# Step sizes from one combined weight, x loaded in two halves, and constant matmuls ahead of it, in a Mamba and windowed-attention kernel

## What was changed

x is loaded in two halves, each with its own semaphore; `centre` and the vectors are loaded from ScalarE's queue. TensorE multiplies a constant bf16 tile twelve times before the first deviations. `W_xproj[:, :8] @ W_dt` is formed on the chip as one 256 x 256 weight (two transposes, a copy, two matmuls, a copy), and the step sizes are matmuls of `u` with it; the rank-8 rows and their copy are gone. The bias `b_dt` comes as a bias of ScalarE's Abs and of a new Relu, written to PSUM in place, and VectorE adds instead of taking the maximum. The B and C rows are multiplied after both halves of the step sizes, and VectorE copies them between its two series. The accumulators of y are begun once the raw step sizes have been read (`up_free`), and not after `du`. GpSimd's scaling of the first layer's weights also waits for the second layer norm.

```diff
+WARM_UPS = 12
...
-        dtr = lnB[0:RANK + 1, :]
+        w_xT = lnB[0:RANK, 0:DI]
+        w_step = lnB[:, BANK:BANK + HALVES * DI].rearrange("p (a n) -> p a n", a=HALVES)
+        warm_tile = bc[:, 0:BANK // 2].bitcast(BF16)
...
-        norm_loads = [(centre[:], k_centre), (xT[:], x)]
-        mod_loads = [(vec_s[:], vecs), (wmod_s, wmod), (ident[:], k_ident)]
+        mod_loads = [(wmod_s, wmod), (ident[:], k_ident)]
+        x_in = [s["x0_in"], s["x1_in"]]
...
-            for dst, src in norm_loads:
-                sp.dma_start(dst, src).then_inc(s["x_in"], 16)
+            for ch in range(NC2):
+                sp.dma_start(xT[:, ch * BANK:(ch + 1) * BANK], x[:, ch * BANK:(ch + 1) * BANK]).then_inc(x_in[ch], 16)
...
-            deviations(lambda ch: chunk(xT, ch), [(s["x_in"], 16 * len(norm_loads))] * NC2)
+            pe.wait_ge(s["warm_up"], 1)
+            for k in range(WARM_UPS):
+                pe.matmul(ps[:, 7, :], warm_tile[:, 0:P], warm_tile, start=True, stop=True)
+            pe.wait_ge(s["centre_in"], 16)
+            deviations(lambda ch: chunk(xT, ch), [(x_in[ch], 16) for ch in range(NC2)])
             ln_variances(0)
             pe.wait_ge(s["silu_c"], 1)
+            pe.wait_ge(s["mod_in"], 16 * len(mod_loads))
...
+            pe.wait_ge(s["mamba_in"], 16 * len(mamba_loads))
+            for m in range(HALVES):
+                mm = pe.transpose(ps[0:RANK, 0, m * P:(m + 1) * P], w_x[:, m, 0:RANK], ident[:])
+            mm.then_inc(s["wxt_ps"], 1)
+
+            def step_weights():
+
+                pe.wait_ge(s["wxt_ok"], 1)
+                for m in range(HALVES):
+                    mm = pe.matmul(ps[:, 1, m * DI:(m + 1) * DI], w_xT[:, m * P:(m + 1) * P], w_dt[0:RANK, :],
+                                   start=True, stop=True, skip_group_check=True)
+                mm.then_inc(s["wstep_ps"], 1)
+
             pe.wait_ge(s["prep_ok"], 1)
             for ch in range(NC2):
                 pe.wait_ge(s["xn_ok"], ch + 1)
                 pe.matmul(ps[:, 2 + ch, :], w_in[:, P:DI], chunk(xn, ch, first=TAPS - 1), start=True, stop=True)\
                     .then_inc(s["xi_ps"], 1)
+                if ch == 0:
+                    step_weights()
+            pe.wait_ge(s["wstep_ok"], 1)
...
             pe.wait_ge(s["conv_ok"], 1)
-            for m in (1, 0):
-                pe.wait_ge(s["u_ok"], HALVES - m)
-                for ch in range(NC2):
-                    mm = pe.matmul(ps[0:RANK, 2 + ch, :], w_x[:, m, 0:RANK], chunk(u[:, m, :], ch),
-                                   start=(m == 1), stop=(m == 0), skip_group_check=True)
-            mm.then_inc(s["dtr_ps"], 1)
+            for m in range(HALVES):
+                for k in (1, 0):
+                    pe.wait_ge(s["u_ok"], HALVES - k)
+                    for ch in range(NC2):
+                        mm = pe.matmul(ps[:, 2 - 2 * m + ch, :], w_step[:, k, m * P:(m + 1) * P], chunk(u[:, k, :], ch),
+                                       start=(k == 1), stop=(k == 0), skip_group_check=True)
+                mm.then_inc(s["dt_ps"], 1)
 
             def bc_rows(ch):
 
                                    start=(m == 0), stop=(m == HALVES - 1))
                 mm.then_inc(s["bc_ps"], 1)
 
-            def step_rows(m):
-
-                for ch in range(NC2):
-                    mm = pe.matmul(ps[:, 2 - 2 * m + ch, :], w_dt[0:RANK + 1, m * P:(m + 1) * P], chunk(dtr, ch),
-                                   start=True, stop=True)
-                mm.then_inc(s["dt_ps"], 1)
-
             pe.wait_ge(s["ln_kept"], NC2 * 2)
-            bc_rows(0)
-            pe.wait_ge(s["dtr_ok"], 1)
-            step_rows(0)
-            bc_rows(1)
-            step_rows(1)
+            for ch in range(NC2):
+                bc_rows(ch)
...
-            pe.wait_ge(s["du_ok"], HALVES)
+            pe.wait_ge(s["up_free"], HALVES)
...
-            act.wait_ge(s["mod_in"], 16 * len(mod_loads))
+            act.dma_start(centre[:], k_centre).then_inc(s["centre_in"], 16)
+            act.dma_start(vec_s[:], vecs).then_inc(s["vecs_in"], 16)
+            act.wait_ge(s["vecs_in"], 16)
             act.activation(silu_c[:], at["c"], ACT.Silu).then_inc(s["silu_c"], 1)
...
+            act.wait_ge(s["wxt_ps"], 1)
+            act.copy(w_xT, ps[0:RANK, 0, 0:DI]).then_inc(s["wxt_ok"], 1)
+            act.wait_ge(s["wstep_ps"], 1)
+            act.copy(w_step.rearrange("p a n -> p (a n)"), ps[:, 1, 0:HALVES * DI]).then_inc(s["wstep_ok"], 1)
...
             for m in range(HALVES):
                 act.wait_ge(s["dt_ps"], m + 1)
-                act.activation(spY[:, m, :], banks(2 - 2 * m), ACT.Abs).then_inc(s["sp_abs"], 1)
+                act.activation(spY[:, m, :], banks(2 - 2 * m), ACT.Abs, bias=at["b_dt"][:, m:m + 1])\
+                    .then_inc(s["sp_abs"], 1)
                 act.wait_ge(s["sp_abs"], m + 1)
                 act.activation(spY[:, m, :], spY[:, m, :], ACT.Exp, scale=-1.0).then_inc(s["sp_y"], 1)
                 act.wait_ge(s["sp_y"], m + 1)
                 act.activation(spT[:, m, :], spY[:, m, :], ACT.Identity, scale=-0.25, bias=epsv[:, 4:5])\
                     .then_inc(s["sp_t"], 1)
+                act.activation(banks(2 - 2 * m), banks(2 - 2 * m), ACT.Relu, bias=at["b_dt"][:, m:m + 1])\
+                    .then_inc(s["sp_relu"], 1)
...
+            dve.memset(warm_tile, 1.0).then_inc(s["warm_up"], 1)
...
-            own.done(dve.memset(dtr, 1.0))
-            own.wait()
-            dve.wait_ge(s["dtr_ps"], 1)
-            dve.tensor_copy(dtr[0:RANK], banks(2, rows=slice(0, RANK))).then_inc(s["dtr_ok"], 1)
-
-            for ch in range(NC2):
-                dve.wait_ge(s["bc_ps"], ch + 1)
-                dve.tensor_copy(bc[:, ch * BANK:(ch + 1) * BANK], ps[:, 4 + ch, :]).then_inc(s["bc_ok"], 1)
-
             def series(m):
...
                 raw = banks(2 - 2 * m)
-                dve.scalar_tensor_tensor(delta_w[:, m, :], raw[:, 0:WARM], 0.0, t[:, 0:WARM], ALU.max, ALU.add)
-                own.done(dve.scalar_tensor_tensor(steps[:, m, WARM:], raw[:, WARM:], 0.0, t[:, WARM:], ALU.max, ALU.add))
-                if m == 0:
-                    own.wait()
-                    dve.sem_inc(s["up_free"], 1)
+                dve.wait_ge(s["sp_relu"], m + 1)
+                dve.tensor_tensor(delta_w[:, m, :], raw[:, 0:WARM], t[:, 0:WARM], ALU.add)
+                own.done(dve.tensor_tensor(steps[:, m, WARM:], raw[:, WARM:], t[:, WARM:], ALU.add))
+                own.wait()
+                dve.sem_inc(s["up_free"], 1)
 
...
-            for m in range(HALVES):
-                series(m)
+            series(0)
+            for ch in range(NC2):
+                dve.wait_ge(s["bc_ps"], ch + 1)
+                dve.tensor_copy(bc[:, ch * BANK:(ch + 1) * BANK], ps[:, 4 + ch, :]).then_inc(s["bc_ok"], 1)
+            series(1)
             for m in range(HALVES):
                 step_sizes(m)
-                if m:
-                    own.wait()
                 tails(m)
                 step_inputs(m)
...
             pool.wait_ge(weights_in[0], 16 * N_LOADS)
+            pool.wait_ge(s["xn_ok"], NC2)
             for a in range(2):
                 pool.tensor_copy(head_halves(w_rot[0])[:, :, a, :], head_halves(w_qkv[0])[:, :, 1 - a, :])\
                     .then_inc(weights_ok[0], 1)
...
-    shared["attn_W_dt"] = np.concatenate([a["L0_attn_W_dt"], a["L0_attn_b_dt"][None]], 0)
```

More of the change, by code:

```diff
@@ L153, in row_banks @@
     return (0, 1) if f == 1 and (ch == 0 or last) else (6, 7)
-VECS = {"ln_w": 1, "ln_b": 1, "c": 1, "flag": 1, "conv_b": HALVES, "D": HALVES, "qk": 4 * LAYERS,
+VECS = {"ln_w": 1, "ln_b": 1, "c": 1, "flag": 1, "conv_b": HALVES, "b_dt": HALVES, "D": HALVES, "qk": 4 * LAYERS,
         "ln_g": LAYERS, "ln_b2": LAYERS, "b2": LAYERS, "b1": 2 * FB * LAYERS}
@@ L305, in adaln_block @@
         fdev, fsq = lnB[:, 0:CW], lnB[:, BANK:BANK + CW]
-        names = """consts_in mod_in mamba_in attn_in silu_c mod_ps mod_sb consts_ok prep_ok a_ok
-            x_in ln_dev ln_sq ln_var_ps ln_eps ln_rstd ln_bc ln_kept hres_ok xn_ok xi_ps conv_ok xc_ps z_ps u_ok zs_ok
-            dtr_ps dtr_ok bc_ps bc_ok b_out c_out c_in dt_ps sp_abs sp_y sp_t sp_ok du_ok up_free up_acc
+        names = """consts_in centre_in x0_in x1_in vecs_in warm_up mod_in mamba_in attn_in silu_c mod_ps mod_sb consts_ok prep_ok a_ok
+            ln_dev ln_sq ln_var_ps ln_eps ln_rstd ln_bc ln_kept hres_ok xn_ok xi_ps conv_ok xc_ps z_ps u_ok zs_ok
+            wxt_ps wxt_ok wstep_ps wstep_ok bc_ps bc_ok b_out c_out c_in dt_ps sp_abs sp_y sp_t sp_relu sp_ok du_ok up_free up_acc
             ct_ps ct_ok dbu_ok dbp_ok tail_ok da_ok h_ok hc_ok y_acc ht_ps ht_ok yt_acc y_up silu_z gated gated_t back_ps gated_up
@@ L327, in adaln_block @@
                        (w_x, W_xproj.rearrange("(m p) n -> p m n", p=P)),
-                       (w_dt[0:RANK + 1], W_dt),
+                       (w_dt[0:RANK], W_dt),
```

(2 more changed lines are left out.)

## The computation

```python
x, z = split(layer_norm(modulated x) @ W_in)       # x: (4, 1024, 128), inner width 256, 64 states
u = silu(causal_conv4(x) + conv_b)
x_dbl = u @ W_xproj                                # 8 + 64 + 64 columns
dt_r, Bm, Cm = x_dbl[..., :8], x_dbl[..., 8:72], x_dbl[..., 72:]
delta = softplus(dt_r @ W_dt + b_dt)
h = h * exp(delta_t * A) + (delta_t * u_t) * B_t   # for each t, 256 x 64 states
y_t = sum over the states of h * C_t
out = residual + ((y + u * D) * silu(z)) @ W_out
# then: two layers of attention in windows of 64, and their feed-forward parts
```

## Where the time went without the edit

| | |
|---|---|
| time, median of 3 runs | 522.79 us (521.91 to 522.85) |
| the profiled execution | 522.4 us; span of its slowest core 520.5 us |
| spans of the 8 cores | 514.6 to 520.5 us |
| mean granted TensorE clock of the cores | 0.950 to 0.954 |
| busy share of the span | TensorE 78%, VectorE 82%, ScalarE 66%, GpSimd 66% |
| GpSimd from 100 to 200 us | busy 100.00 us |
| VectorE from 100 to 200 us | busy 99.14 us |

### One profiled run, no edit

The page is one execution under the profiler, slowest core; times in us unless marked ns, Lnnn a source line. Parts: engine busy times, 40 slices in busy tenths (PEclk is TensorE's granted clock), DMA queues, the critical chain, the costliest instruction groups (busy, mean ns, idle before and its releaser), DMA issues. The chain is left out here.

```text
span 520.5 us, 7128 instructions; the slowest of 8 cores (514.6 to 520.5 us)
## 1 busy us (share of the span) xinstructions
PE 408.2 (78%) x2110; PEld 252.4 (48%) x2110; DVE 426.8 (82%) x789; ACT 344.2 (66%) x590; POOL 344.2 (66%) x267
## 2 busy tenths in 40 slices
PE   5989339777777777777777777788997988998986
PEld 3733235444444444444444444446555966556863
DVE  1573989999999999999999999965677856587843
ACT  2105738888888888888888888871456843535831
POOL 1340079999999999999999999961542422352320
PEclk9979657999999999999999999998897999998999
DMA  8600643333333333333333333000630000030000
GB/s 226 172 1 19 236 162 135 127 122 121 122 122 123 122 121 123 122 123 121 122 122 123 123 124 126 31 2 0 223 81 2 1 1 0 3 81 1 1 1 23
DMA packets 15883, 46.97 MB, mean 90 GB/s; under 512 B 2275, under 2 KB 5014, under 8 KB 15462
## 3 DMA queue, kind: packets, MB, share of 16 engines
q1 hardware_dynamic: 15670, 46.20, 26.6%
q0 software_dynamic: 176, 0.33, 0.4%
HBM read 44.11 MB, written 0.57 MB: 86 GB/s over the span
## 5 line engine op out<-in xcount | busy, mean ns | idle before, releaser
L1402 POOL TENSOR_TENSOR arena<-arena 128x836 f32<-128x836 f32 x128 | 252.1, 2019 | 36.6 <-DVE arena L1101 36.6
L1143 DVE TENSOR_TENSOR_SCAN arena<-ps,arena 128x580 f32<-128x580 f32 x128 | 181.9, 1421 | 2.4
L822 ACT ACTIVATE ps<-arena 128x1024 f32<-128x1024 f32 x128 | 143.6, 1122 | 43.4 <-DVE arena L1143 32.3
L535 PE MATMUL ps<-ident,arena 128*128 128x128 f32 x512 | 82.1, 284 | 69.5 <-DVE arena L1143 53.5
L542 PE MATMUL ps<-arena,ident 128*128 128x512 f32 x256 | 132.8, 601 | 0.7 <-ACT arena L832 0.7
L535 PEld LDWEIGHTS ps<-ident,arena 128*128 128x128 f32 x512 | 55.1, 143 | 131.7 <-DVE arena L1143 105.2
L832 ACT ACTIVATE arena<-ps,arena 128x256 f32<-128x256 f32 x256 | 105.4, 463 | 2.0 <-PE ps L535 1.9
L1134 DVE SCALAR_TENSOR_TENSOR arena<-ps,arena 128x444 f32<-128x444 f32 x128 | 76.1, 595 | 0.6 <-DVE arena L1126 0.6
L1453 POOL TENSOR_TENSOR arena<-arena 128x512 f32<-128x512 f32 x18 | 18.7, 1041 | 38.5 <-DVE arena L1270 38.5
L542 PEld LDWEIGHTS ps<-arena,ident 128*128 128x128 f32 x256 | 39.2, 193 | 1.4 <-ACT arena L832 1.4
L549 PEld LDWEIGHTS ps<-arena,ident 128*128 128x128 f32 x128 | 24.4, 190 | 31.4 <-issue 24.0
(11 more groups left out here) (192 smaller groups left out, 570.2 us busy)
## 6 DMA issues: line engine op xcount, KB each, us to landing
arena<-b_rows SPq DMA_DIRECT2D x64, 512.0 KB, 3.7
arena<-c_rows SPq DMA_DIRECT2D x1, 2176.0 KB, 12.6
arena<-arena SPq DMA_DIRECT2D x4, 512.0 KB, 5.6
first_weights<-in_k_tables SPq DMA_DIRECT2D x1, 1280.0 KB
arena<-in_k_tables SPq DMA_DIRECT2D x1, 1280.0 KB
first_weights<-in_ffn_wqkv SPq DMA_DIRECT2D x1, 768.0 KB
arena<-in_ffn_wqkv SPq DMA_DIRECT2D x1, 768.0 KB
xT<-in_x SPq DMA_DIRECT2D x1, 512.0 KB, 5.1
```

The lines of the kernel that those rows point to most:

```text
L535: mm = pe.transpose(bank[:, b * DI + m * P:b * DI + (m + 1) * P], hst[G % STATES][:, m, tokens], ident[:])
L822: act.activation(decay(m), steps[:, m, :], ACT.Exp, scale=A[:, m, G:G + 1]).then_inc(s["da_ok"], 1)
L1143: dve.tensor_tensor_scan(hst[G % STATES][:, m, :], decay(m)[:, WARM:], dBu[G % 3][:, m, WARM:], start[:, G % 2, m:m + 1], ALU.mult, ALU.ad ...
L1402: pool.tensor_tensor(dBu[G % 3][:, m, EARLY:], du[:, m, EARLY:], B_row[G % ROWS_B][:, EARLY:], ALU.mult)\
```

## On the chip

About level: a run takes 0.32% less time than it did.

The changed kernel takes 521.12 us (median of 20 runs, 519.37 to 523.76) against 522.85 us before in the same rounds: the ratio is 0.9968, with a 95% interval of 0.9957 to 0.9979. It is faster by 0.3%, about 1.7 us, where 7.8 us had been forecast. 521.1 us lies above the stated range of 511 to 519 us. Some executions run some per cent longer, with a lower granted clock on the cores of a die; all times and ratios of this text leave them out.

The account below looks back on a forecast made before the run. One chain, from normalising x to the step inputs GpSimd waits for, was taken to bound the kernel. Terms -4.5 - 1.8 + 0.8 - 3.8 + 1.5 = -7.8 us gave 515.0 us, between 511.0 and 519.0.

Parts of the forecast that it names:

- The chain up to the step inputs: Normalise x twice, convolve, project to step sizes, softplus, step inputs `du`; claimed to bound the kernel, GpSimd waiting until 68.3 us.
- the front: Start through first layer norm: 1.5 us for deviations and earlier x, 3 us for variances, modulation and broadcasts; 4.5 us gained.
- the second norm: Second layer norm: tensor_scalar takes 1.55 us beside GpSimd's scaling, 0.55 alone; with GpSimd waiting and the next operation, 1.8 us gained.
- the new step sizes: Last convolution matmul to first step sizes: rank-8 copy and first B and C matmuls go, with hand-overs; 3.8 us gained.
- its end to the convolution on TensorE, with the combined weight: Between second norm and convolution: building the combined weight between the two projections costs 0.8 us.
- from there to GpSimd's first product: Behind the first step sizes: Relu passes and two B/C copies between the series make VectorE finish 1.5 us later.
- The contention: Second norm's 128x512 tensor_scalar: 0.55 us alone, 1.55 us while GpSimd scales tables; part of the 1.8 us gain.
- a microsecond off that chain should be one off the end: Loop start: GpSimd waits for the step inputs until 68.3 us, then is busy without a gap, so savings reach the end.
- The way out: No lasting faster TensorE level, and B and C reach GpSimd late: 524 us; chances 0.03 same, 0.04 slower.
- Earlier accumulators gain nothing: Accumulators of y begun earlier: no gain claimed, because GpSimd sets the loop's start.

Follow-up runs that it names:

- the front alone: Kernel before plus x in halves, constant matmuls, two loads from ScalarE's queue and GpSimd's wait for the second norm; step sizes as before: 517.0 us, ratio 0.9867.

## Review

### Why the prediction was wrong

**The direction was right, the size was not: a gain of 7.8 us was forecast and 1.7 us came.** Main cause: the first scan of the loop had to wait for a row of B that was still behind another transfer. On the slowest core of the changed kernel VectorE sat idle for 5.92 us, "<-DMA b_rows", before its third product, which stands ahead of the first scan. With that one transfer order turned round (rows of B first, then the 2.2 MB broadcast of C) the changed kernel took 516.4 us in place of 521.1, and the wait was gone on all eight cores.

**The chain up to the step inputs was read right in its mechanisms, and somewhat too large.** The prediction had added up what the front, the second norm and the new step sizes take off the path to the loop's first product on GpSimd: -7.8 us. On the slowest cores that product moved from 68.32 to 60.99 us, -7.3. That this is so close is in part luck, as the slowest core after is not the one that reaches the loop last: the latest core moved from 68.32 to 62.86 us, -5.5, and the average of the eight -5.2. Term by term, forecast and measured between the same instructions on the slowest cores:

| stretch | forecast | measured |
|---|---|---|
| up to the end of the first layer norm | -4.5 | -3.1 (20.71 to 17.60 us) |
| second layer norm | -1.8 | -1.4 (9.94 to 8.57 us long) |
| its end to the convolution on TensorE, with the combined weight | +0.8 | -0.2 |
| convolution to the first step sizes | -3.8 | -3.9 |
| from there to GpSimd's first product | +1.5 | +1.25 |

The front was over-sized. Up to the end of the first deviations 1.1 us were won (9.94 to 8.81 us) where 1.5 had been counted, and behind them 2.0 us where 3 had been. It had been counted as if the faster level of TensorE lasted through the first norm; it was lost again ahead of the broadcasts. The windows of the slowest core after (us, busy time of each engine, granted clock, DMA) show it:

```profile
5.50:9.00 3.50, 2.22 (x7) 0.74 (x7) 0.25 (x1) 0.69 (x2) 0.00 (x0) 1.00 0.86 245
9.00:12.40 3.40, 3.40 (x28) 3.40 (x28) 1.13 (x2) 1.13 (x3) 2.62 (x4) 0.84 0.92 257
12.40:16.00 3.60, 3.60 (x17) 3.54 (x18) 1.61 (x5) 0.00 (x0) 0.76 (x1) 0.50 1.02 275
```

The granted clock is 1.00 (2.4 GHz) up to 9 us and 0.50 (1.2 GHz) from 12.4 us, after a stretch in which TensorE did nothing but matmuls of one column. Its broadcasts in that last window took 3.76 us, no less than the 3.56 us before. The contention was right: the 128x512 tensor_scalar of the second norm went from 1.55 to 0.55 us once GpSimd no longer worked beside it. But only four of the eight cores of the kernel before had it (1.55 or 1.56 us; 0.55 on the others), and in the changed kernel GpSimd's weights landed after the norm on five cores, the slowest among them, so that the new wait decided on three only. The Trainium skill, SBUF — State Buffer, section "Who interferes with whom", says that a VectorE `tensor_scalar` in a mode that uses both port pairs and a GpSimd operation exclude each other on the shared pair, the second one blocked until the first is done; the trace agrees in kind, 1.0 us lost beside GpSimd products of 1.37 us.

**The step that failed is the first one: "a microsecond off that chain should be one off the end", because GpSimd waits for the step inputs and is then busy without a gap.** GpSimd was busy without a gap, but it did not set the end; VectorE did. From VectorE's first scan to its last it was 271.7 us on the slowest core of the kernel before, of the changed one and of each of the five other kernels that were run (and on 53 of their 56 cores together), whether the first scan came 3.05, 4.28 or 9.07 us after GpSimd's first product. What moves the end is the first scan, and the step inputs are only one of three things it waits for. The others are TensorE's accumulators and the third row of B, and in the changed kernel the row came last.

**The third row of B is where the gain went.** The change brought the step inputs 7.3 us forward on the slowest core, but the write-out of the rows of B only 2.8 us (49.86 to 47.04 us), since their matmuls and copies were put behind those of the step sizes. The margin between them shrank by 4.5 us. In the kernel before, the row landed at 68.39 us, 2.6 us before VectorE came to the third product (72.13 less the 1.13 us that it waited for TensorE). So the shift alone would have made a wait of 1.9 us. The other 4.0 us came from the transfers: the row landed 18.5 us after the write-out before and 22.5 us after it in the changed kernel, at 69.57 us. The three cores that waited 5.7 to 5.9 us are the three on which it took 22.3 to 22.5 us; on the other five it took 17.4 to 20.0 us, in the kernel before 17.8 to 21.5. Why it took longer on those three stays open. The row stands on the same queue behind a transfer that takes 14.7 us, and from its own issue to its landing it took 13.4 to 16.8 us on the cores before and 13.1 to 17.7 after; issued ahead of that transfer it took 5.8 to 8.9. The Trainium skill, DMA: Bandwidth & Descriptors, section "Queues, rings and completion order", says that a queue's descriptors are consumed in ring order on each DMA engine; the trace agrees, as the same row caused no wait at all once it was issued ahead.

Two runs with parts of the change fit this. With the front alone, which brings both paths forward alike (3.5 us on average over the cores), the kernel took 517.0 us, less than with everything (521.1), and waited for the row on two cores, at most 1.73 us. With the new step sizes alone, the rows of B were written out 4.5 us later on average and the step inputs came no earlier, as the convolution started 1.8 us later on average and lost up to 2.1 us at TensorE's lower level; it took 529.0 us, more than before, with a wait of 5.0 us for the row on the slowest core. And the same transfer order in the kernel before changed nothing (523.75 us, ratio 1.0001): the wait did not exist until the change.

**The way out was seen and mispriced.** The prediction named late rows of B and C as the strongest way to no gain, but tied it to a second failure (constant matmuls that leave TensorE without a lasting faster level) and to GpSimd, and gave the same time and a longer one 7% together. It happened on VectorE: GpSimd's own wait for the row was 1.05 us, VectorE's 5.92. The prediction had put the rows' delay against the step sizes at some 6 us (5.8 measured: from the first step sizes to the write-out of B 2.6 us before, 8.4 after) and never asked how much slack the third row had had, which was 2.6 us.

**"Earlier accumulators gain nothing" was wrong too.** It rested on the same reading of GpSimd. Once the row of B was in time, the first scan followed GpSimd's first product by 3.05 us where it had been 4.28: the 1.1 us wait for TensorE was gone. With the distance from first to last scan unchanged, that should be worth 1.2 us at the end; no run with this part alone shows it. The changed kernel as it stands hides it. With it, the kernel with the rows of B first came to 516.4 us, 7.1 us under the 523.5 of the kernel before in the same rounds. That is near the forecast, but not by the forecast's sum, which had this term at nothing and others too large.

On the slowest core after, 1.8 us more were lost between the last scan and the end (176.2 to 178.0 us). It is not on every core of the changed kernel: on two other late cores of the same execution it was 175.9 us. What decides it there stays open.

### What to carry to other kernels

Before shortening the path to a loop's first step, list everything that this step waits for, in the program order of the engine that sets the pace, with the time at which each arrives; the one that arrives second to last bounds the gain. An engine that is busy without a gap need not be the one that sets the end: compare the distance from first to last instruction of each candidate, and take the one whose distance stays the same when its start moves. A small transfer that is needed first belongs in front of a large one that is needed later, even if the order has cost nothing so far: here one exchange of two issues was worth 4.7 us.

### What the runs showed of the hardware

TensorE's level at the start can't be read from the granted clock alone. In the kernel before, the windows up to 24.3 us all list 1.00, while the first deviations took 0.94 us each and the same operation 0.56 us at 19.3 us; without the constant matmuls it is the same:

```profile
4.20:10.00 5.80, 3.89 (x4) 1.34 (x5) 0.69 (x1) 0.69 (x2) 0.05 (x1) 1.00 0.81 200
```

There four deviations took 4.15 us, at a listed clock of 1.00. The duration of a matmul of known shape is the better witness.

Two halves of a load are not each early. Whole, x let its first matmul start at 6.36 us on the slowest core before; in halves the second half let its matmul start only at 7.85 us, on the slowest core after, with the later loads already issued behind it. The first half alone could be used from 4.41 us on, on core 4 without the constant matmuls.

The cores of one execution reach the loop at quite different times, though all do the same work: 62.3 to 68.3 us before, 58.3 to 62.9 us after. In the kernel before, the four late ones (66.5 to 68.3 us) are the four on which VectorE's operation of the second norm met GpSimd's scaling and took 1.55 us; the four without the collision arrive at 62.3 to 63.5. The time is that of the slowest, so a gain has to reach the cores that are late.
